# Side work of the routed tiles moved to other steps of the attention; down weights loaded in its last batch

### What does this kernel compute?

```
x = x + tanh(g_xattn[0]) * mlstm(layernorm(x), ctx, ctx, ...)      # stage 1
x = x + tanh(g_ffn[0])   * lookup_ffn(layernorm(x), W1, W2)        # stage 1
x = x + tanh(g_xattn[1]) * gqa(layernorm(x), ctx, Wq, Wk, Wv, Wo)  # stage 2: 16 heads of 128, 4 key
                                                                   # heads, RMS norm, rope, 512 keys
h = layernorm(x)                                                   # stage 3: top-1 of 8 experts
e = argmax(h @ router)
x = x + tanh(g_ffn[1]) * (silu(h @ gate[e]) * (h @ up[e])) @ down[e]
```

### Which lines change?

The routed tiles' stages move to other steps. Two of TensorE's waits fall away or move with them. The rope tables, the angle work tiles, the first feed-forward's w2 and lnT2 now lie in one tile `last`, and the down weights are loaded into the same tile once all rope work of the last batch is done; `experts` has no load of its own any more, and its TensorE waits for the down weights together with gate and up.

```diff
-    FIRST_AT = {"stats": 1, "norm": 2, "turn": 4, "logits": 9, "rank": 10, "slot": 10, "scatter": 11}
-    SECOND_AT = {"stats": 7, "norm": 8, "turn": 11, "logits": 13, "rank": 16, "slot": 16, "scatter": 17}
-    LAST_AT = {"stats": 24, "norm": 25, "turn": 27, "logits": 28, "rank": 30, "slot": 30, "scatter": 31}
+    FIRST_AT = {"stats": 3, "norm": 6, "turn": 8, "logits": 9, "rank": 10, "slot": 10, "scatter": 11}
+    SECOND_AT = {"stats": 11, "norm": 14, "turn": 15, "logits": 16, "rank": 17, "slot": 17, "scatter": 18}
+    LAST_AT = {"stats": 24, "norm": 27, "turn": 28, "logits": 29, "rank": 30, "slot": 30, "scatter": 31}
...
                 for e in range(4):
                     load_late(sp, e)
+                sp.wait_ge(roped, ROPES * B)
+                load_last(sp)
...
                             pe.wait_ge(rt.placed, TPB * b - 1)
-                        if b > 0 and r == FIRST + 5:
-                            pe.wait_ge(rt.chosen, TPB * b)
                         if b > 0 and r == FIRST + 6:
                             pe.wait_ge(rt.placed, TPB * b)
...
-                        if b > 0 and r == FIRST + 1:
+                        if b > 0 and r == FIRST + 2:
                             pe.wait_ge(rt.lnT_done, TPB * b - 1)
-                        if b > 0 and r == FIRST + 3:
+                        if b > 0 and r == FIRST + 4:
                             pe.wait_ge(rt.lnT_done, TPB * b)
...
-                            pe.wait_ge(q_low, QUERIES * b + {4: 2, 11: 4, 27: 8}[i])
+                            pe.wait_ge(q_low, QUERIES * b + {8: 3, 15: 5, 28: 8}[i])
                             rt.turn(pe, n, rps[:, 0, 0:D])
...
-                            pe.wait_ge(raw_done, ROPES * b + {9: 9, 13: 10, 28: 12}[i])
+                            pe.wait_ge(raw_done, ROPES * b + {9: 9, 16: 11, 29: 12}[i])
                             rt.score(pe, n, pps[:, 0, 0:EXPERTS])
...
-                            if i == 16:
-                                pe.wait_ge(raw_done, ROPES * b + 11)
                             rt.count(pe, n, pps[:, 0, EXPERTS:2 * EXPERTS])
...
-                for e in range(EXPERTS):
-                    sp.dma_start(down[:, e * IC * D:(e + 1) * IC * D].rearrange("p (c d) -> p c d", c=IC),
-                                 t["down"][e].rearrange("(c p) d -> p c d", p=P)).then_inc(down_in[e // 2 > 0], 16)
...
+            def load_last(sp):
+                for e in range(EXPERTS):
+                    sp.dma_start(last[:, e * IC * D:(e + 1) * IC * D].rearrange("p (c d) -> p c d", c=IC),
+                                 t["down"][e].rearrange("(c p) d -> p c d", p=P)).then_inc(down_in, 16)
```

More of the change, by code:

```diff
@@ L329, in mlstm_and_ffn @@
 def mlstm_and_ffn(nc, X, lnT, ctx, ctxT, cols, Gr, Mr, selr, scale_row, const, ident, w1, w2, gains, lnT2, loads, pos,
-                  pos_ready, sc):
+                  pos_ready, sc, ang, turns):
     HH = M_HEADS // HALF
@@ L379, in mlstm_and_ffn @@
         posf = m.sb("r_posf", [P, 2 * TILES])
-        ang = m.sb("r_ang", [P, 2 * TILES, ROT])
-        turns = m.sb("r_turns", [P, 2 * TILES, ROT])
         angle_step = m.sem("r_angle_step")
@@ L918, in gqa_attention @@
 def gqa_attention(nc, t, X, lnT, wq, wk, wv, wo, kcos, ksin, qcos, qsin, gains, const, ident, loads, sc, kw, qw,
-                  rope_loads, load_early, load_late, rt):
+                  rope_loads, load_early, load_late, load_last, rt):
     ROPES = KT_TILES + TPB * KV_HEADS
@@ L1675, in scatter, with experts @@
                                 self.row[:, n % 2, :], None).then_inc(self.scattered[n % 2], 16)
-def experts(nc, t, rt, gate, up, sorted_x, gains, ident, const, out, loads):
+def experts(nc, t, rt, gate, up, down, sorted_x, gains, ident, const, out, loads):
     LAST = SLOT_TILES - 1
@@ L1682, in experts @@
         m = Memory(nc, st)
-        down = m.sb("down", [P, EXPERTS * IC * D])
         xs = m.sb("g_xs", [P, SLOT_TILES, ROW])
@@ L1703, in experts @@
         yps = m.ps("g_yps", 2)
-        down_in = [m.sem(f"g_down_in{k}") for k in range(2)]
         totals_done = m.sem("g_totals_done")
@@ L1788, in down_proj @@
                 def down_proj(e, i):
[L1789 to L1792, removed]
                     if i == 0:
@@ L1960, in flamingo @@
         sc = later[:, 6144:8192].rearrange("p (k t r) -> p k t r", k=2, t=2 * TILES)
+        last = mem.sb("last", [P, EXPERTS * IC * D])
+        kcos = last[:, 0:2048].rearrange("p (t r) -> p t r", t=2 * TILES)
+        ksin = last[:, 2048:4096].rearrange("p (t r) -> p t r", t=2 * TILES)
+        qcos = last[:, 4096:5120].rearrange("p (t r) -> p t r", t=TILES)
+        qsin = last[:, 5120:6144].rearrange("p (t r) -> p t r", t=TILES)
+        lnT2 = last[:, 6144:8192].rearrange("p (c s) -> p c s", c=DC)
+        down_in = mem.sem("down_in")
         up_in = mem.sem("up_in")
@@ L1973, in flamingo @@
         norm_w_in = mem.sem("norm_w_in")
-        lnT2 = Memory(nc, aw).sb("lnT2", [P, DC, TOK])
         fw = stack.enter_context(ExitStack())
-        w2 = Memory(nc, fw).sb("w2", [P, FC, D])
+        ang = last[:, 2048:3072].rearrange("p (t r) -> p t r", t=2 * TILES)
+        turns = last[:, 3072:4096].rearrange("p (t r) -> p t r", t=2 * TILES)
+        w2 = last[:, 0:2048].rearrange("p (c d) -> p c d", c=FC)
         w1_in = mem.sem("w1_in")
@@ L2058, in flamingo @@
             mlstm_and_ffn(nc, X, lnT, ctx, ctxT, cols, Gr, Mr, selr, scale_row, const, ident, w1, w2, gains,
-                          lnT2, [(w1_in, 16), (w2_in, 16)], pos, (pos_in, 16), sc)
+                          lnT2, [(w1_in, 16), (w2_in, 16)], pos, (pos_in, 16), sc, ang, turns)
         fw.close()
@@ L2063, in flamingo @@
             m = Memory(nc, attn)
[L2064 to L2067, removed]
             def load_early(sp):
@@ L2081, in load_late @@
                              t["up"][e].rearrange("(c p) i -> p c i", p=P)).then_inc(up_in, 16)
+            def load_last(sp):
+                for e in range(EXPERTS):
+                    sp.dma_start(last[:, e * IC * D:(e + 1) * IC * D].rearrange("p (c d) -> p c d", c=IC),
+                                 t["down"][e].rearrange("(c p) d -> p c d", p=P)).then_inc(down_in, 16)
             gqa_attention(nc, t, X, lnT2, wq, wk, wv, wo, kcos, ksin, qcos, qsin, gains, const, ident,
                           [(attn_w_in, 64)], sc, kw, qw,
-                          [(norm_w_in, 32)], load_early, load_late, rt)
+                          [(norm_w_in, 32)], load_early, load_late, load_last, rt)
         aw.close()
-        experts(nc, t, rt, gate, later, sorted_x, gains, ident, const, out,
-                [(gate_in, 16 * EXPERTS), (up_in, 16 * EXPERTS)])
+        experts(nc, t, rt, gate, later, last, sorted_x, gains, ident, const, out,
+                [(gate_in, 16 * EXPERTS), (up_in, 16 * EXPERTS), (down_in, 16 * EXPERTS)])
 def kernel(**inputs):
```

### What does the profiler show before the change?

One profiled execution on the slowest core, in us unless ns is written; L12 is line 12 of the kernel. 1 busy time (PEld: TensorE's weight loads), 2 busy tenths in 40 slices (PEclk: granted clock), 3 DMA queues, 4 the chain that ended last, 5 costly groups with the idle time before them and its releaser, 6 DMA issues. The chain is left out here.

```text
span 847.9 us, 11103 instructions
## 1 busy us (share of the span) xinstructions
PE 733.3 (86%) x3696; PEld 553.7 (65%) x3696; DVE 541.8 (64%) x1260; ACT 363.3 (43%) x734; POOL 297.9 (35%) x438
## 2 busy tenths in 40 slices
PE   0579999998467899997999997999997999659997
PEld 0268787777343577874787774788765888526664
DVE  0686656554548788875788866879856887413332
ACT  0312231312105666663666654666645666311110
POOL 0111425253247334551344623444704452201111
PEclk9855599799789999999899998999998999869999
DMA  8700000000039980000000000000020030380000
GB/s 267 275 1 1 0 1 2 1 0 0 0 112 311 308 288 1 2 2 13 1 14 14 1 1 14 1 20 8 0 98 3 13 113 1 127 283 11 16 19 9
DMA packets 22437, 49.75 MB, mean 59 GB/s; under 512 B 3136, under 2 KB 13762, under 8 KB 21712
## 3 DMA queue, kind: packets, MB, share of 16 engines
q1 hardware_dynamic: 20304, 45.60, 16.4%
q0 software_dynamic: 1360, 3.21, 1.0%
q10 hardware_dynamic: 720, 0.27, 0.1%
HBM read 45.87 MB, written 20.88 MB: 79 GB/s over the span
## 5 line engine op out<-in xcount | busy, mean ns | idle before, releaser
L1095 POOL TENSOR_SCALAR c_probs<-c_probs,c_inv 128x512 f32<-128x512 f32 x128 | 88.6, 692 | 249.9 <-DVE c_inv L1258 249.6
L1147 ACT ACTIVATE c_probs<-c_sps,c_bias,c_scale 128x512 f32<-128x512 f32 x128 | 99.5, 778 | 130.6 <-DVE c_bias L1253 130.3
L1246 DVE TENSOR_REDUCE c_nmax<-c_sps 128x1 f32<-128x512 f32 x128 | 87.6, 684 | 49.8 <-PE c_sps L1443 49.0
L1467 PE MATMUL c_ops<-c_PTh,c_Vh 128*128 128x256 f32 x256 | 91.7, 358 | 5.7 <-ACT c_attnT L1159 3.8
L1383 PE MATMUL c_pps<-later,c_kvT 128*128 128x512 f32 x180 | 89.9, 624 | 4.1 <-DMA c_kvT<-in_ctxT 4.1
L1263 DVE TENSOR_TENSOR c_PTl<-c_tps,c_PTh 128x512 fp32r<-128x512 f32 x128 | 87.4, 682 | 5.3 <-ACT c_PTh L1152 5.3
L1443 PE MATMUL c_sps<-c_KTh,c_qTh 128*128 128x512 f32 x128 | 70.8, 553 | 15.6 <-DVE c_qTl L1270 12.8
L1452 PE MATMUL c_tps<-const,c_probs 128*128 128x128 f32 x512 | 78.2, 276 | 0.0
L1152 ACT ACTIVATE c_PTh<-c_tps 128x512 fp32r<-128x512 f32 x128 | 75.5, 589 | 3.2 <-PE c_tps L1452 2.9
L1480 PE MATMUL c_wps<-wo,c_attnT 128*128 128x256 f32 x256 | 75.5, 380 | 0.0
L1467 PE MATMUL c_ops<-c_PTh,c_Vl 128*128 128x256 f32 x256 | 72.1, 282 | 0.0
(11 more groups left out here) (250 smaller groups left out, 1542.5 us busy)
## 6 DMA issues: line engine op xcount, KB each, us to landing
sorted_x<-in_empty SPq DMA_DIRECT2D x1, 16416.0 KB, 57.0
shared<-in_gate SPq DMA_DIRECT2D x8, 512.0 KB, 55.4
later<-in_up SPq DMA_DIRECT2D x8, 512.0 KB, 4.3
down<-in_down SPq DMA_DIRECT2D x8, 512.0 KB, 8.1
g_xs<-sorted_x SPq DMA_DIRECT2D x15, 256.5 KB, 3.5
later<-in_wqT SPq DMA_DIRECT2D x1, 2048.0 KB, 13.5
wo<-in_woT SPq DMA_DIRECT2D x1, 2048.0 KB, 18.5
X<-in_x SPq DMA_DIRECT2D x1, 1024.0 KB, 7.1
```

Of the source, the lines that this page charges most:

```text
L1095: pool.tensor_scalar(probs[:, i % 3, :], probs[:, i % 3, :], inv[:, i:i + 1], 1.0, ALU.mult, ALU.mult).then_inc(normed, 1)
L1147: act.activation(probs[:, i % 3, :], sps[:, i % 2, :], ACT.Exp, bias=bias[:, i:i + 1], scale=scale[:, i:i + 1], accum_out=total[:, i:i + 1 ...
L1246: dve.tensor_reduce(nmax[:, i:i + 1], sps[:, i % 2, :], AX.X, ALU.max, negate=True).then_inc(max_done, 1)
L1467: last = pe.matmul(ops[:, 0, 0:2 * P], v[:, k, kv * HD:(kv + 1) * HD], pt[:, pair % 2, k, :, :].rearrange("p h s -> p (h s)"), start=(k == ...
```

### How fast was the old version?

| | |
|---|---|
| time, median of 3 runs | 847.6 us (846.59 to 848.74) |
| the profiled execution | 849.66 us, span 847.9 us |
| busy share of TensorE (PE), VectorE (DVE), ScalarE (ACT), GpSimd (POOL) | 86%, 64%, 43%, 35% |
| scores of the attention, first and last start | 275.1 us and 721.6 us |
| routing of the last tile and expert tiles | from 733.5 us |
| down weights, issue to landing, median of 8 loads | 8.1 us |
| scatters of a routed tile, issue to landing, median of 8 | 4.6 us |

### What was predicted before the run?

The prediction took TensorE as the attention's limit, busy over 90% of the time. It summed 847.6 - 15 (attention) - 3 (end) to about 830 us, range 821 to 839, with chance 0.94 of faster.

### Faster or slower?

Run time went down by 2.0%.

The kernel after takes 831.05 us (median of 10 runs, 829.27 to 842.51), the kernel before 847.9 us (10 runs beside it). The ratio is 0.9797, 95% interval 0.9747 to 0.9847: 16.85 us faster, which is 2% give or take half a per cent. Ratios leave out executions more than 1.5% above the kernel's fastest, and the medians hold them, so a ratio can differ from that of the two medians. The profiled execution took 829.79 us.

What follows compares the result with a forecast made beforehand.

Steps and rivals of the forecast that it cites:

- 15 us in the attention: Three later attention batches: 5 us saved in each by the shorter wait and the higher clock, 15 us in three.
- 3 us at the end: Last tile's scatter: with the down weights already loaded it lands in 2.5 to 4 us instead of 6.7, saving about 3.
- The wait, 2.9 us a batch: Start of each later batch: VectorE no longer stops at step 2, so the query's low part starts 2.9 us earlier.
- The total of 12.8 us: TensorE's wait for the query's low part, 4.14 us in one batch, said to total 12.8 us over three batches.
- The clock, 2 of 3.1 us a batch: Behind TensorE's gap in each later batch: half clock over 6.2 us costs about 3.1 us, of which 2 were counted.
- waits that the slow TensorE hid: Behind the gap: at full clock the short chain through VectorE shows some hidden waits, so 2 of 3.1 us count.
- 5 us a batch: Each later attention batch: wait and clock gains together, 15 us in three batches.
- the clock should stay high behind a gap of near 1 us: Each later batch: TensorE's remaining gap, near 1 us, should let the clock stay high.
- the half clock behind the idle time stays: At the end, after the idle time around the last scatter: TensorE's half clock stays, so no gain was counted.
- The predicted way to the slower side: Second tile's adjacent steps (15 to 18): 2 us TensorE waits per hand-over, half clock behind; 852 us, chance of slower 0.03.

### Why the prediction came out as it did

It said 830 us, made of 15 us in the attention and 3 us at the end; measured are 831.05 us. The wait, the half clock behind it and the slow scatter were there and went as it said, but that the sum is as near as this is partly luck. Both terms were too small: the two stretches measured 16.4 and 5.1 us, 21.5 us together against 18 us. And 4.6 us of that do not show in the medians, whose difference is 16.85 us.

The times below are of profiled executions. A batch's mark is VectorE's sum of the batch's second finished token tile (L1285); "the three later batches" reach from the mark of batch 0 to that of batch 3.

**The main cause** is the order of two instructions in VectorE's stream at the start of each later batch. The routed tile's normalise stood ahead of the low part of the next query and waited 3.27 us for GpSimd's power; TensorE, which needed that query, waited 4.14 us with it. The change puts the normalise at step 6. With nothing changed but the normalise, moved from step 2 to step 3, behind the query, the three later batches took 330.35 us instead of 343.66 us, 13.3 of the 16.4 us that the whole change gains there (327.28 us). The early load of the down weights alone left them at 343.57 us. The Trainium skill says in "TensorE: Matmul & The Clock Gate", section "Architectural detail: the array is 16× 32×32, not 1× 128×128", that VectorE's queue is strictly first in, first out; this trace agrees, the query's tile was ready at 399.0 us and its low part was taken up at 402.11 us, behind the normalise.

**The wait, 2.9 us a batch predicted:** the step-4 scores start 10.27 us after the batch's mark (400.91 - 390.64) instead of 13.82 us, 3.55 us earlier. The estimate counted the skipped wait, and that part was right: with the normalise alone moved and the statistics left at step 1 these scores came 2.96 us earlier. What it left out is that the statistics' 0.6 us at step 1 go as well, ahead of the next row maximum. The total of 12.8 us that the prediction gave to three batches is of four waits; the three (4.1, 4.2 and 4.2 us) are 12.5 us of it, and the fourth, in batch 0, is 0.2 us.

**The clock, 2 of 3.1 us a batch predicted:** before, TensorE ran 6.2 us at 0.50 of full speed behind each gap. When the gap was filled with 28 products for nothing and the wait left where it was, the clock stayed at 1.00 and the three batches took 337.20 us, 2.15 us a batch less. The Trainium skill, "TensorE: Matmul & The Clock Gate", section "Terms", puts the penalty of a throttled stretch at its length times the missing share of the clock, by which 6.2 us would cost 3.1 us as an estimate. The measurement decides: 2.15 us are won back, about 1 us less. The prediction's reason, waits that the slow TensorE hid, covers 0.3 us of this in the first of the batches; the larger part is that the same products took 6.41 us at half clock and 3.81 us at full, 2.60 us apart and not 3.1 us, and why isn't known.

Wait and clock together were put at 5 us a batch, 15 us in all; they measured 16.4 / 3 = 5.5 us. The remaining 3.1 us between the normalise moved alone and the full change come with the rest of the first tile's moves: with the second and last tile's stages put back to their old steps the three batches still took 327.28 us. They are not spread evenly: 2.6 of the 3.1 us are in the last batch. There, with the normalise alone moved, TensorE still idled 1.28 us, and its clock was at 0.50 for some 3.4 us behind that; in the full change it idled 0.60 us and the clock stayed at 1.00. So the prediction's step, that the clock should stay high behind a gap of near 1 us, held for the 0.6 us gaps of the full change, and in two of three batches for gaps of 1.2 to 1.3 us. Which of the first tile's moves shortens the gap further, the other stages' or the normalise's from step 3 to 6, wasn't tested by itself; the statistics' 0.6 us are the size of the difference.

**The end, 3 us predicted:** it measured 5.1 us. The term was sized by the scatter alone, and there it was right: 6.68 us with 4 MB of down weights on the DMA engines, 3.09 us without, 3.6 us less. With the early load alone the scatter took 3.19 us and the stretch behind the attention 109.9 us instead of 115.2 us. The first load of sorted rows behind it was 0.3 us shorter (2.96 to 2.66 us), which the prediction left out. It also said that the half clock behind the idle time stays, and that step held in part: the first gate projection is still slow (3.41 us before, 3.36 us after), but the first up projection went from 2.52 to 1.72 us. This gain isn't constant: gate and up together took 5.93, 5.76 and 5.62 us in the three profiled executions that load late, and 5.62, 5.08 and 4.36 us in the three that load early. The last 0.4 us are the last tile's router products, 1.03 us before and 0.63 us after. They run ahead of the scatter, and took 1.03 to 1.04 us in the other five profiled executions, two with the early load among them, so they are no effect of the load; their cause is open.

**The predicted way to the slower side** was a wait of 2 us a batch, with a half clock behind it, where the second tile's stages stand in neighbouring steps. The wait is there, at that place, but 0.76 us long, and the clock stays at 1.00; with these stages put back it was gone, waits for ScalarE's copy of the attention's output (`c_attnT`) were 2.1 us longer in its place, and the three batches took as long.

**What stays open:** the two stretches give 21.5 us (16.4 + 5.1), the medians 16.85 us. In the profiled pair, which is 19.87 us apart, 1.6 us are lost up to the first mark. The other 3 us are the distance of the two profiled executions from their medians: 849.66 us is 1.8 us above the one of before, 829.79 us is 1.3 us below the one of after. Up to the first mark six profiled executions differ by 13.75 us; no run here separates that spread from an effect of the new memory layout.

### What carries over to other kernels?

In a statically interleaved stream, look at what stands ahead of an urgent instruction on its own engine: side work that waits for a third engine belongs behind the instruction that the bottleneck is waiting for, and one step can be most of the gain. An idle gap of the bottleneck can have a second price in the clock behind it (here 2.15 us behind a gap of 4.14 us), and filling the gap with work for nothing is a cheap way to measure it. A small transfer on the critical path is worth clearing of bulk loads: here the scatter fell from 6.68 to 3.09 us, and the 4 MB cost nothing that the trace shows in the last batch, once their memory was free (343.57 against 343.66 us for the three later batches).

### What did the runs show of the hardware?

The clock can stay at half speed for long while TensorE is busy all the time, and for how long differs between executions of the same instructions. Windows of the first stage, before (length, busy by engine with counts, PEclk; values between 0.50 and 1.00 are means of the two levels, 1.2 and 2.4 GHz, over the window):

```profile
80.00:100.00 20.00, 20.00 (x85) 16.29 (x87) 9.01 (x19) 5.91 (x7) 8.16 (x5) 0.59 0.00 1
100.00:120.00 20.00, 20.00 (x100) 16.74 (x97) 10.86 (x21) 4.36 (x6) 4.32 (x6) 0.78 0.00 1
```

and of the kernel with the normalise at step 3, whose code is the same up to there:

```profile
80.00:100.00 20.00, 20.00 (x75) 15.12 (x71) 9.28 (x19) 7.86 (x8) 7.41 (x7) 0.50 0.00 1
100.00:120.00 20.00, 20.00 (x75) 15.74 (x74) 6.84 (x15) 3.92 (x4) 5.51 (x5) 0.50 0.00 0
120.00:140.00 20.00, 20.00 (x83) 17.51 (x82) 10.78 (x21) 5.36 (x8) 4.22 (x6) 0.67 0.00 1
```

TensorE is busy in all of both, 20.00 of 20 us, but 100 matmuls go through from 100 to 120 us at a clock of 0.78 and only 75 at 0.50. The end of the attention's first batch comes at 389.02 us in the one and at 402.77 us in the other, 13.75 us later. From 40 to 160 us the granted clock falls short of full by 36.0 us in the one and 47.8 us in the other (each 20 us window times its missing share, summed), so as an estimate 11.8 of the 13.75 us are the clock's. The attention's three later batches themselves repeat to a tenth of a microsecond: 343.66 us before and 343.57 us with only the early load of the down weights, 327.28 us both in the full change and with the first tile's new steps alone beside that load. Where executions scatter, stretches of the trace tell kernels apart that the times can't.
